# A transformer stack's round in a new order: products with the values in four parts, query scaling on GpSimd, the norm's weights on ScalarE

## The chip, the core and the metric

The kernel runs on one NeuronCore of a Trainium2 chip. The metric is device time in microseconds (us) of the whole program, lower is better. An engine is named as in the profile: PE is TensorE's matmuls, PEld its weight loads, DVE is VectorE, ACT is ScalarE, POOL is GpSimd, SP is SyncE, which issues the DMAs. The program has two stages one after the other. Stage A, an encoder block over 4 x 1024 rows of 128, is not touched. Stage B, a stack of six layers over the same rows, is what the change is about.

## The reference, cut to what matters

```python
# stage B, per layer i; x is (4, 1024, 128), 16 heads of 64, windows of 32 rows
def attn_layer(x, Wqkv, qs, ksc, Wo):
    q, k, v = jnp.split(x @ Wqkv, 3, -1)            # 3 x 1024 columns
    q, k, v = (sh(q), sh(k), sh(v))                 # heads apart
    q = l2norm(q) * qs
    k = l2norm(k) * ksc
    q = q * cos * scale + rotate_half(q) * sin * scale
    k = k * cos * inv + rotate_half(k) * sin * inv
    out = local_attention(q, k, v)                  # each window sees itself and the one before
    return out.transpose(0, 2, 1, 3).reshape(b, n, INNER) @ Wo

def ffn_layer(x, g, bln, W1, b1, W2, b2):
    mu = x.mean(-1, keepdims=True)
    var = ((x - mu) ** 2).mean(-1, keepdims=True)
    xn = (x - mu) / jnp.sqrt(var + 1e-05) * g + bln
    a, gate = jnp.split(xn @ W1 + b1, 2, -1)        # 2 x 341 columns
    return a * jax.nn.gelu(gate, approximate=False) @ W2 + b2

for i in range(6):
    x = attn_layer(shift_tokens(x), ...) + x
    x = ffn_layer(shift_tokens(x), ...) + x
```

## The kernel before

Stage B cuts the 4096 rows into 32 tiles of 128, so six layers are 192 tile steps. It is a software pipeline written out by hand: in round T each engine works on several tiles at once, and the number behind a step's name is how many tiles that step is ahead. Every engine has its own list of steps for a round (`pe_round`, `act_round`, `dve_round`, `pool_round`, `sp_round`), carries it out strictly in the written order, and meets the others through semaphores. `rounds` writes eight rounds out, because the tile's place in its sequence picks tables and buffers: five lead-in rounds, then per layer a loop that runs the eight rounds three times, and a second copy of the eight rounds for the last batch, in which the next layer's weights are loaded. The loop code is therefore long, above all on PE, each of whose float32 products (not the transposes) is two LDWEIGHTS and two MATMUL records in the trace.

The steps that matter here:

- Projections: `project(off, i)` makes the queries (i = 0) or keys (i = 1) of a tile, 1024 columns in the one accumulator PS_QK (L901), `values` the values in PS_MIX (L946). PS_QK is free again when ACT has squared it (L1092) and DVE has read it three times.
- Unit vectors: DVE sums the squares per head (`square_sums`, L1187), POOL raises the 16 sums to -1/2 (`norms`, L1358 and L1360), DVE multiplies PS_QK by the rotary tables (`turn_cos` L1200, `turn_sin` L1210), the two halves are added (queries on POOL, L1367; keys on DVE, L1217), and DVE scales both by the norms (`normed`, L1227). PE transposes them in halves (L998), ACT copies them out (L1115).
- Scores: `masks` (L920) and `scores` (L931), 64 small products of 64 x 32 by 64 x 64 in one row, into PS_ATT. DVE takes the row maximum and subtracts it (`row_max`, L1236 and L1238), ACT exponentiates (L1121), PE transposes the weights (L956), ACT copies (L1127).
- Products with the values: `pv` (L970), again 64 small products, in two calls that stand one behind the other. They read V_WINDOWS, which SP fills from V_ROWS with ten DMAs a round (`spread_v`, L1395 to L1398). DVE divides by the sums (`att_out`, L1260), PE transposes (L984) and multiplies by Wo (`out_project`, L1032), DVE adds the input (`residual`, L1270), SP shifts the rows of MID (L1405, L1407).
- Feed-forward: DVE takes mean and variance (`stats`, L1277 to L1281), POOL the inverse root (`rstd`, L1373), DVE normalises (`xn`, L1287), PE transposes (L1009), DVE applies the norm's weights out of PSUM (`xn_affine`, L1294), PE makes both halves of the hidden layer (`ff_up`, L1019), ACT the gate (L1141), DVE the product (`hidden`, L1304), PE goes down (`ff_down`, L1043), DVE adds (`finish`, L1312).

PS_TR, PS_MIX and PS_ATT are used in turn by several steps, so their order on PE and ACT is bound by who has read them.

Of the kernel before, what the change touches and what calls it, by code (L numbers as in the profile page):

```python
# [776 lines left out]
def stage_b(nc, X, wqkv, wo, w1, w2, b1, b2, lngb, scales, rope, mask, ident, out):  # L777

    ctx = ExitStack()
    with ctx:  # L780
# [6 lines left out]
        def sem(name):  # L787
# [78 lines left out]
        def rounds(e, first, one_round):  # L866

            for T in range(first, 0):
                one_round(T, T % TPB, None)
            with e.Fori(0, DEPTH) as L:  # L870
                with e.Fori(0, BATCH - 1) as b:
                    for r in range(TPB):
                        one_round((L * BATCH + b) * TPB + r, r, None)
                for r in range(TPB):
                    one_round((L * BATCH + (BATCH - 1)) * TPB + r, r, L)
# [8 lines left out]
        def pe_round(e, T, r, L):  # L884

            def project(off, i):

                t, s = T + off, (r + off) % 2
                if i == 0:
                    wait(e, "xsT_ready", t + 1)  # L890
                    wait(e, "turned", 2 * t)
                    if L is not None and r + off == TPB:
                        e.wait_ge(S["q_load"], L * 16 + 32)
                else:
                    wait(e, "turned", 2 * t + 1)
                    if L is not None and r + off == TPB:
                        e.wait_ge(S["kv_load"], L * 16 + 32)
                e.sem_inc(S["pe_step"], 1)
                for j in range(2):
                    col = (2 * i + j) * 512  # L900
                    x = e.matmul(PS_QK[:, 512 * j:512 * j + 512], TILE_T[s][:, :], Wqkv[:, col:col + 512], start=True, stop=True)  # L901
                x.then_inc(S["qk_ps"], 1)

            def enter(off):

                t, s = T + off, (r + off) % 2
                if isinstance(T, int):
                    wait(e, "v_ready", 2 * t)
                wait(e, "gelu_ready", 3 * t - 6)
# [13 lines left out]
            def scores(off):  # L923

                t, s = T + off, (r + off) % 2
                wait(e, "qkT_ready", 4 * t + 4)
                e.sem_inc(S["pe_step"], 1)
                for p in range(PAIRS):
# [726 lines left out]
```

## Time and profile before

| | before |
|---|---|
| timed runs, median of 3 | 6660.79 us (6642.75 to 6661.42) |
| the profiled execution | 6617.36 us |
| its span in the trace | 6614.6 us |
| mean granted clock of PE | 0.903 |
| busy share PE, PEld, DVE, ACT, POOL | 78%, 52%, 78%, 52%, 36% |
| stage B | from about 2380 us to the end, some 64% of the span |

A row of the timeline is one merged group of instructions: its start, its time, engine, line, operation, output <- inputs, count, and in brackets how long the engine had been idle before it and what ended that. "issue" means that the engine waited for nothing that the profile shows.

### The profile page before, as it was taken

How to read it: one execution, taken by the hardware profiler on the slowest of the kernel's cores; microseconds unless marked ns; L12 is line 12 of the kernel's file. 1: busy time of each engine (PE TensorE's matmuls, PEld its weight loads, DVE VectorE, ACT ScalarE, POOL GpSimd, SP SyncE). 2: the span in 40 equal slices, each digit the busy share in tenths (PEclk: the TensorE clock that was granted, in tenths of full speed). 3: DMA queues.
4: the chain of work that ended last, by engine and by line, in shares of the span. 5: the costliest groups of instructions: out<-in, count | busy, mean ns of one | idle time of the engine just before them, and what ended most of it. 6: DMA issues, size and time to landing. Idle time of an engine off the chain costs nothing.

```text
span 6614.6 us, 191105 instructions
## 1 busy us (share of the span) xinstructions
PE 5148.7 (78%) x76690; PEld 3438.1 (52%) x76885; DVE 5147.0 (78%) x8424; ACT 3466.0 (52%) x5388; POOL 2411.6 (36%) x2366
## 2 busy tenths in 40 slices
PE   6856875786587558888888888888888888888887
PEld 2244134224413436666666666666666666666665
DVE  5676768566676868888888888888888888888888
ACT  3571464257146425555555555555555555555555
POOL 1050013004001334444444444444444444444444
PEclk8897798689779889999999999999999999999999
DMA  1000000000000022222222222222222222222223
GB/s 41 10 2 17 10 4 1 20 10 1 15 10 6 1 56 58 58 55 71 56 53 57 65 61 57 56 65 63 53 57 59 68 58 55 55 73 52 57 58 80
DMA packets 261734, 281.45 MB, mean 43 GB/s; under 512 B 132171, under 2 KB 147493, under 8 KB 259878
## 3 DMA queue, kind: packets, MB, share of 16 engines
q1 hardware_dynamic: 260902, 269.26, 15.9%
q8 instruction: 656, 10.75, 0.7%
q14 instruction: 176, 1.44, 0.1%
HBM read 36.93 MB, written 8.39 MB: 7 GB/s over the span
## 4 chain that ended last, share of the span: by engine, by line
PE 24%; DVE 14%; issue 11%; POOL 9%; DVEq 4%; ACT 2%; POOLq 1%; DMA 0%; SPq 0%; ACTq 0%
PE b_PS_QK L901 6%; POOL b_TURN_COS L1367 3%; POOL b_INV_NORM L1360 3%; PE b_PS_TR L998 3%; DVE b_ATT_OUT L1260 2%; DVE b_TURN_COS L1200 2%; PE b_PS_MIX L1032 2%; PE b_PS_ATT L931 2%; POOL b_RSTD L1373 2%; PE b_PS_ATT L970 2%; DVE b_SQUARE_SUM L1187 2%; PE b_PS_MIX L1019 2%; PE b_PS_MIX L946 2%; DVEq L1258 2%; DVE b_ROW_SUM L1248 2%
## 5 line engine op out<-in xcount | busy, mean ns | idle before, releaser
L1360 POOL TENSOR_TENSOR b_INV_NORM<-b_SQUARE_SUM,b_NHALF 128x16 f32<-128x16 f32 x391 | 1148.1, 2936 | 57.5
L901 PE MATMUL b_PS_QK<-b_Wqkv,b_TILE_T 128*128 128x512 f32 x1564 | 825.6, 651 | 129.0 <-DVE b_TURN_COS L1200 105.2
L628 DVE TENSOR_REDUCE a_MAX_HALF<-a_PS_MAX 128x1 f32<-128x512 f32 x1024 | 642.9, 684 | 246.2 <-PE a_PS_MAX L288 227.6
L498 ACT ACTIVATE a_PROBS_T<-a_PS_WIDE 128x1024 f32<-128x1024 f32 x512 | 513.0, 1025 | 549.9 <-PE a_PS_WIDE L310 546.9
L1358 POOL TENSOR_SCALAR b_SQUARE_SUM<-b_SQUARE_SUM 128x16 f32<-128x16 f32 x391 | 98.9, 253 | 1856.2 <-DVE b_SQUARE_SUM L1187 1856.2
L1121 ACT ACTIVATE b_PROBS<-b_SHIFTED 128x1024 f32<-128x1024 f32 x194 | 205.0, 1057 | 849.0 <-DVE b_SHIFTED L1238 849.0
L288 PE MATMUL a_PS_MAX<-a_K_PACK,a_Q_PACK 64*128 64x512 bf16 x1024 | 430.4, 442 | 181.2 <-DVE a_MAX_HALF L628 164.7
L1092 ACT ACTIVATE b_SQUARES<-b_PS_QK 128x1024 f32<-128x1024 f32 x391 | 401.7, 1027 | 258.3 <-PE b_PS_QK L901 258.3
L1187 DVE TENSOR_REDUCE b_SQUARE_SUM<-b_SQUARES 128x16 f32<-128x1024 f32 x391 | 466.0, 1192 | 90.5 <-ACT b_SQUARES L1092 90.3
L1210 DVE TENSOR_TENSOR b_TURN_SIN<-b_PS_QK,b_ROPE 128x512 f32<-128x512 f32 x782 | 499.6, 680 | 0.7
L271 PE MATMUL a_PS_MAX<-a_PROBS_T,a_IDENT_BF 128*128 128x128 bf16 x5120 | 317.5, 223 | 233.5 <-DVE a_PROBS_T L547 233.5
L998 PE MATMUL b_PS_TR<-b_IDENT,b_UNIT_QK 128*128 128x128 f32 x3120 | 486.1, 291 | 15.5 <-issue 13.9
L1227 DVE TENSOR_TENSOR b_UNIT_QK<-b_TURN_COS,b_INV_NORM 128x1024 f32<-128x1024 f32 x390 | 477.9, 1225 | 25.0 <-POOL b_TURN_COS L1367 4.7
L901 PEld LDWEIGHTS b_PS_QK<-b_Wqkv,b_TILE_T 128*128 128x128 f32 x1564 | 281.2, 200 | 395.0 <-issue 380.1
L473 ACT ACTIVATE a_PROBS_T<-a_HIDDEN_T,a_SIGN_BIAS 128x1024 bf16<-128x1024 uint16 x384 | 436.5, 1139 | 94.8 <-DVE a_HIDDEN_T L572 51.8
L931 PE MATMUL b_PS_ATT<-b_K_T,b_Q_T 64*32 64x64 f32 x24832 | 329.6, 232 | 198.2 <-issue 197.3
L1200 DVE TENSOR_TENSOR b_TURN_COS<-b_PS_QK,b_ROPE 128x1024 f32<-128x1024 f32 x391 | 475.1, 1215 | 0.4
L970 PE MATMUL b_PS_ATT<-b_V_WINDOWS,b_PROBS_T 64*32 64x64 f32 x24832 | 334.2, 228 | 179.5 <-issue 173.4
L1367 POOL TENSOR_TENSOR b_TURN_COS<-b_TURN_COS,b_TURN_SIN 128x1024 f32<-128x1024 f32 x195 | 457.9, 2348 | 3.1 <-DVE b_TURN_SIN L1210 3.1
L207 POOL TENSOR_SCALAR a_SIGN_STEP<-a_SIGN_SUM 128x1 f32<-128x1 f32 x168 | 47.6, 284 | 1121.2 <-ACT a_PROBS_T L473 1113.6
L1236 DVE TENSOR_REDUCE b_ROW_MAX<-b_PS_ATT 128x16 f32<-128x1024 f32 x194 | 237.6, 1225 | 259.0 <-PE b_PS_ATT L931 252.5
L271 PEld LDWEIGHTS a_PS_MAX<-a_PROBS_T,a_IDENT_BF 128*128 128x128 bf16 x5120 | 295.6, 100 | 255.1 <-DVE a_PROBS_T L547 255.1
(204 smaller groups left out, 11353.6 us busy)
## 6 DMA issues: line engine op xcount, KB each, us to landing
b_V_WINDOWS<-b_V_ROWS SPq DMA_DIRECT2D x1170, 128.0 KB
b_V_WINDOWS<-b_V_ROWS SPq DMA_DIRECT2D x780, 64.0 KB
b_Wqkv<-wqkv_dram SPq DMA_DIRECT2D x7, 1024.0 KB, 5.1
b_SHIFTED_IN<-b_H SPq DMA_DIRECT2D x197, 32.0 KB
b_SHIFTED_IN<-b_H SPq DMA_DIRECT2D x197, 31.8 KB
b_MID<-b_MID SPq DMA_DIRECT2D x194, 31.8 KB
parts_dram<-a_QK_PARTS SPq DMA_DIRECT2D x24, 256.0 KB, 2.5
a_Q_PACK<-parts_dram SPq DMA_DIRECT2D x384, 16.0 KB
```

The lines of the kernel that those rows point to most:

```text
L271: x = e.matmul(PS_MAX[t // 3][:, P * (t % 3):P * (t % 3) + P], IDENT_BF[:, :], IS_ABOVE[:, t, P * c:P * c + P], start=(c == 0), stop=(c == ...
L498: e.activation(PROBS_T[:, u % 8, :], PS_WIDE[u % 2][:, :], ACT.Exp, scale=AD ** -0.5).then_inc(S["exp"], 1)
L628: e.tensor_reduce(MAX_HALF[:, a, qt, h:h + 1], PS_MAX[h][:, :], AX.X, ALU.max).then_inc(S["mx_red"], 1)
L901: x = e.matmul(PS_QK[:, 512 * j:512 * j + 512], TILE_T[s][:, :], Wqkv[:, col:col + 512], start=True, stop=True)
L970: x = e.matmul(PS_ATT[WIN * w:WIN * w + WIN, 512 * h + DH * p:512 * h + DH * p + DH], PROBS_T[64 * h:64 * h + 64, p, WIN * w:WIN * w + WIN ...
L998: x = e.transpose(PS_TR[hb][:, P * j:P * j + P], UNIT_QK[:, i, c:c + P], IDENT[:, :])
L1187: e.tensor_reduce(SQUARE_SUM[:, i, :], SQUARES[:, i, :].rearrange("p (h d) -> p h d", d=DH), AX.X, ALU.add)\
L1200: return e.tensor_tensor(TURN_COS[:, i, :].rearrange("p (h d) -> p h d", d=DH), PS_QK[:, :].rearrange("p (h d) -> p h d", d=DH), ROPE[:, 2 ...
L1210: x = e.tensor_tensor(t2[:, :, WIN * hf:WIN * hf + WIN], v[:, :, WIN * (1 - hf):WIN * (1 - hf) + WIN], ROPE[:, 2 * i + 1, tp, WIN * hf:WIN ...
L1227: e.tensor_tensor(UNIT_QK[:, i, :].rearrange("p (h d) -> p h d", d=DH), TURN_COS[:, i, :].rearrange("p (h d) -> p h d", d=DH), INV_NORM[:, ...
L1360: e.tensor_tensor(INV_NORM[:, i, :], SQUARE_SUM[:, i, :], NHALF[:, :], ALU.pow).then_inc(S["rn_ready"], 1)
L1367: e.tensor_tensor(TURN_COS[:, i, :], TURN_COS[:, i, :], TURN_SIN[:, i, :], ALU.add).then_inc(S["summed"], 1)
```

## The change

The stack's rounds are written out anew. Query products now run three tiles ahead, attention's second half one and the feed-forward part zero (before: four, two and one). Everything else is the same computation on the same tiles:

- The 64 products with the values stand in four parts of 16, with a query transpose, the norm's transpose, the hidden layer and the next tile's entry between them. The scores are also cut in four calls, but these stand directly behind each other. The keys' two projection halves are apart, with the values' second half and `ff_down` between them; the values' first half stands in the next round.
- `normed` of the queries is POOL's, behind its own addition. `xn_affine` is ACT's, as one activation with scale and bias. DVE has neither.
- Semaphores are split by queries and keys and by half, and more waits stand where a buffer is reused.
- SP puts the loads of the next layer behind the round's other DMAs: queries' weights in round 4 of the last batch (before: 3), keys' and values' in round 5 (before: round 4, as its first action), Wo in 6, the hidden weights in 7. The feed-forward part checks its weights with a counter of its own layer in round 0.
- The lead-in's pipeline is one tile shorter.

GpSimd's list, before. UNIT_QK is not written here:

```order
L1367 TENSOR_TENSOR b_TURN_COS<-b_TURN_COS,b_TURN_SIN 128x1024
L1373 TENSOR_TENSOR b_RSTD<-b_VAR_EPS,b_NHALF 128x1
L858 REGISTER_ALU
L1358 TENSOR_SCALAR b_SQUARE_SUM<-b_SQUARE_SUM 128x16
L1360 TENSOR_TENSOR b_INV_NORM<-b_SQUARE_SUM,b_NHALF 128x16
```

The same list now, from the queries' inverse norm over the end of a round to the keys' in the next one:

```order
L1464 TENSOR_TENSOR b_INV_NORM<-b_SQUARE_SUM,b_NHALF 128x16
L1471 TENSOR_TENSOR b_TURN_COS<-b_TURN_COS,b_TURN_SIN 128x1024
L859 REGISTER_ALU
L1485 TENSOR_TENSOR b_UNIT_QK<-b_TURN_COS,b_INV_NORM 128x1024
L1477 TENSOR_TENSOR b_RSTD<-b_VAR_EPS,b_NHALF 128x1
L1462 TENSOR_SCALAR b_SQUARE_SUM<-b_SQUARE_SUM 128x16
L1464 TENSOR_TENSOR b_INV_NORM<-b_SQUARE_SUM,b_NHALF 128x16
```

The queries' norm, addition and scaling now stand in one row ahead of the next round's root of the variance.

PE's list around the products with the values, before (a count is of products in the code):

```order
L956 MATMUL b_PS_TR<-b_IDENT,b_PROBS 128x128 x8
L858 REGISTER_ALU
L1009 MATMUL b_PS_MIX<-b_IDENT,b_NORMED 128x128
L858 ISA
L970 MATMUL b_PS_ATT<-b_V_WINDOWS,b_PROBS_T 32x64 x64
L998 MATMUL b_PS_TR<-b_IDENT,b_UNIT_QK 128x128 x4
```

And now:

```order
L1001 MATMUL b_PS_ATT<-b_V_WINDOWS,b_PROBS_T 32x64 x16
L1045 MATMUL b_PS_TR<-b_IDENT,b_UNIT_QK 128x128 x4
L1060 MATMUL b_PS_MIX<-b_IDENT,b_NORMED 128x128
L1045 MATMUL b_PS_TR<-b_IDENT,b_UNIT_QK 128x128 x4
L1001 MATMUL b_PS_ATT<-b_V_WINDOWS,b_PROBS_T 32x64 x16
L1080 MATMUL b_PS_MIX<-b_NORMED_T,b_W_UP 128x128 x2
L1080 MATMUL b_PS_MIX<-b_NORMED_T,b_W_UP 85x128
L1080 MATMUL b_PS_MIX<-b_NORMED_T,b_W_UP 128x128 x2
L1080 MATMUL b_PS_MIX<-b_NORMED_T,b_W_UP 85x128
L1001 MATMUL b_PS_ATT<-b_V_WINDOWS,b_PROBS_T 32x64 x16
```

One row of 64 small products became rows of 16 (the fourth follows behind the entry's transpose); `scores`, L931 before and L942 now, is still one row of 64.

SP's list in round 5 of the last batch now, where the keys' and values' weights are fetched:

```order
L1516 DMA b_V_WINDOWS<-b_V_ROWS 32x512
L1523 DMA b_MID<-b_MID 127x64
L1525 DMA b_MID<-b_MID 1x16x4
L859 REGISTER_ALU
L1534 ISA
L1534 DMA b_SHIFTED_IN<-b_H 128x64
L1535 ISA
L1535 DMA b_SHIFTED_IN<-b_H 127x64
L1537 ISA
L1537 DMA b_SHIFTED_IN<-b_H 1x16x4
L1582 ISA
L1582 DMA b_Wqkv<-wqkv_dram 128x2048
```

The load now stands behind the shift of MID, which waits for `residual`; before, it stood ahead of round 4's ten value DMAs.

The core of the diff:

```diff
@@ pe_round
-                for p in range(4 * hb, 4 * hb + 4):
+                for p in (2 * part, 2 * part + 1):
@@ act_round
+            def xn_affine(off):
+                t = T + off
+                wait(e, "xnT_ps", t + 1)
+                e.activation(NORMED_T[:, :], PS_MIX[0][:, 3 * P:], ACT.Identity, scale=LN_GB[:, 0:1], bias=LN_GB[:, 1:2])\
+                    .then_inc(S["xnT_ready"], 1)
@@ act_round, the order
+                square(2, 1)
+                copy_p(1, 0)
+                copy_p(1, 1)
+                copy_v(2, 0)
+                copy_v(2, 1)
+                xn_affine(0)
+                gates(0)
+                leave_first(3)
+                keys_before(2)
+                copy_qk(2, 0, 0)
+                copy_qk(2, 0, 1)
+                square(3, 0)
+                copy_o(1, 0)
+                copy_o(1, 1)
+                copy_qk(2, 1, 0)
+                copy_qk(2, 1, 1)
                 exps(2)
@@ dve_round, the order
+                stats(0)
+                row_sum(1)
+                square_sums(2, 1)
+                xn(0)
+                new_tables(2, 1)
+                turn_sin(2, 1)
+                turn_cos(2, 1).then_inc(S["k_turned"], 1)
+                sum_inverse()
+                add_turned(1)
+                att_out(1)
+                normed(2, 1)
+                hidden(0)
+                square_sums(3, 0)
+                new_tables(3, 0)
+                turn_sin(3, 0)
+                residual(1)
+                turn_cos(3, 0).then_inc(S["q_turned"], 1)
                 row_max(2)
+                finish(0)
@@ pool_round
+            def normed(off, i):
+                t = T + off
+                e.drain()
+                wait(e, "q_tr", 2 * t)
+                e.sem_inc(S["pool_step"], 1)
+                e.tensor_tensor(UNIT_QK[:, i, :].rearrange("p (h d) -> p h d", d=DH),
+                                TURN_COS[:, i, :].rearrange("p (h d) -> p h d", d=DH),
+                                INV_NORM[:, i, :].unsqueeze(2).to_broadcast([P, HEADS, DH]), ALU.mult)\
+                    .then_inc(S["q_normed"], 1)
@@ sp_round
             if L is not None and r == 5:
+                load_kv(e, L)
```

## Rows read from the trace of the kernel before

**Rows 1.** The page: busy time, share of the span, instructions.

```profile
PE 5148.7 (78%) x76690; PEld 3438.1 (52%) x76885; DVE 5147.0 (78%) x8424; ACT 3466.0 (52%) x5388; POOL 2411.6 (36%) x2366
```

**Rows 2.** Timeline, one row of the stack: start us, us, engine, line.

```profile
4299.71 1.23 DVE L1217 TENSOR_TENSOR b_TURN_COS<-b_TURN_COS,b_TURN_SIN 128x1024 f32<-128x1024 f32 x1
...
4305.40 1.54 PE L931 MATMUL b_PS_ATT<-b_K_T,b_Q_T 64*32 64x64 f32 x128
...
4306.87 1.98 PE L901 MATMUL b_PS_QK<-b_Wqkv,b_TILE_T 128*128 128x512 f32 x4
...
4314.65 1.49 PE L1019 MATMUL b_PS_MIX<-b_NORMED_T,b_W_UP 128*128 128x128 f32 x12
...
4318.85 1.23 DVE L1217 TENSOR_TENSOR b_TURN_COS<-b_TURN_COS,b_TURN_SIN 128x1024 f32<-128x1024 f32 x1
```

**Rows 3.** Timeline, DVE: first and last of 194 row maxima.

```profile
2412.70 1.22 DVE L1236 TENSOR_REDUCE b_ROW_MAX<-b_PS_ATT 128x16 f32<-128x1024 f32 x1
...
6582.06 1.23 DVE L1236 TENSOR_REDUCE b_ROW_MAX<-b_PS_ATT 128x16 f32<-128x1024 f32 x1 [0.90 <-PE b_PS_ATT L931]
```

**Rows 4.** Table by stretch; the first line names the columns.

```profile
core 0: us, PE busy (x) PEld busy (x) DVE busy (x) ACT busy (x) POOL busy (x), PEclk, DMA share, GB/s
3200.00:4200.00 1000.00, 843.69 (x15499) 633.11 (x15545) 831.36 (x1200) 560.16 (x920) 473.07 (x276) 0.94 0.23 58
4299.70:4318.80 19.10, 17.27 (x337) 12.84 (x338) 17.95 (x26) 13.04 (x23) 10.28 (x6) 1.00 0.26 66
4328.30:4333.00 4.70, 4.70 (x40) 2.15 (x41) 3.89 (x6) 1.06 (x1) 1.65 (x2) 0.64 0.02 4
```

**Rows 5.** Waits, 2400 to 6600 us: who, releaser, us, times, longest.

```profile
PE b_PS_ATT L931 <- issue: 197.3, 95, 3.0
PE b_PS_ATT L970 <- issue: 173.4, 106, 5.1
```

**Rows 6.** Timeline of PE, the next round's scores and what follows.

```profile
4324.54 1.20 PE L931 MATMUL b_PS_ATT<-b_K_T,b_Q_T 64*32 64x64 f32 x94
...
4328.26 0.54 PE L931 MATMUL b_PS_ATT<-b_K_T,b_Q_T 64*32 64x64 f32 x34 [2.52 <-issue]
...
4328.73 3.23 PE L901 MATMUL b_PS_QK<-b_Wqkv,b_TILE_T 128*128 128x512 f32 x4
```

**Rows 7.** Timeline of PE, products with the values, two rounds later.

```profile
4360.80 0.67 PE L970 MATMUL b_PS_ATT<-b_V_WINDOWS,b_PROBS_T 64*32 64x64 f32 x28 [2.23 <-issue]
```

**Rows 8.** DMA queues, 3200 to 4200 us: packets, MB, share.

```profile
q8 instruction: 137, 2.24, 0.9%
```

**Rows 9.** DMA queues, 4325.5 to 4326.2 us: packets, MB, share.

```profile
q8 instruction: 1, 0.02, 8.3%
```

**Rows 10.** Groups by shape, 2400 to 6600 us: busy us, mean ns, idle before.

```profile
L1227 DVE TENSOR_TENSOR b_UNIT_QK<-b_TURN_COS,b_INV_NORM 128x1024 f32<-128x1024 f32 x390 | 477.9, 1225 | 25.0 <-POOL b_TURN_COS L1367 4.7 <-issue 0.3
L1367 POOL TENSOR_TENSOR b_TURN_COS<-b_TURN_COS,b_TURN_SIN 128x1024 f32<-128x1024 f32 x194 | 455.6, 2348 | 3.1 <-DVE b_TURN_SIN L1210 3.1
L1373 POOL TENSOR_TENSOR b_RSTD<-b_VAR_EPS,b_NHALF 128x1 f32<-128x1 f32 x193 | 306.3, 1587 | 307.1 <-DVE b_VAR_EPS L1281 307.1
L1141 ACT ACTIVATE b_GATE<-b_PS_MIX,b_B_UP 128x128 f32<-128x128 f32 x386 | 121.0, 364 | 305.1 <-PE b_PS_MIX L1019 305.0
L1294 DVE TENSOR_SCALAR b_NORMED_T<-b_PS_MIX,b_LN_GB 128x128 f32<-128x128 f32 x193 | 77.7, 403 | 0.7 <-PE b_PS_MIX L1009 0.7
```

**Rows 11.** Timeline, from the keys' or queries' square sum to POOL's addition.

```profile
4302.93 1.20 DVE L1187 TENSOR_REDUCE b_SQUARE_SUM<-b_SQUARES 128x16 f32<-128x1024 f32 x1
...
4304.73 2.93 POOL L1360 TENSOR_TENSOR b_INV_NORM<-b_SQUARE_SUM,b_NHALF 128x16 f32<-128x16 f32 x1
...
4307.63 2.35 POOL L1367 TENSOR_TENSOR b_TURN_COS<-b_TURN_COS,b_TURN_SIN 128x1024 f32<-128x1024 f32 x1
```

**Rows 12.** Timeline of SP's queue, the first DMA behind the residual.

```profile
4304.43 0.65 SPq L1405 DMA_DIRECT2D b_MID<-b_MID  x1
```

**Rows 13.** The page, DMA issues: count, KB each, median us to landing.

```profile
b_Wqkv<-wqkv_dram SPq DMA_DIRECT2D x7, 1024.0 KB, 5.1
```

More of the change, by code:

```diff
@@ L864, in parity_count, with rounds @@
             return tile * (per_tile // 2) + (per_tile - per_tile // 2 * side)
-        def rounds(e, first, one_round):
-            for T in range(first, 0):
-                one_round(T, T % TPB, None)
+        def rounds(e, one_round):
+            for T in range(-5, 0):
+                one_round(T, T % TPB, None, None)
             with e.Fori(0, DEPTH) as L:
@@ L1023, in out_project @@
-            def out_project(off):
-                t = T + off
-                if L is not None and r + off == TPB:
-                    e.wait_ge(S["a_load"], L * 16 + 32)
-                for hb in range(2):
-                    wait(e, "ot_ready", 2 * t + (hb + 1))
-                    e.sem_inc(S["pe_step"], 1)
-                    for j in range(4 * hb, 4 * hb + 4):
-                        x = e.matmul(PS_MIX[1][:, 0:P], ATT_OUT_T[:, j, :], Wo[:, j, :], start=(j == 0), stop=(j == 7))
-                x.then_inc(S["wo_ps"], 1)
+                if i == 1:
+                    wait(e, "xnT_ready", t + 1)
@@ L1035, in ff_down @@
             def ff_down(off):
                 t = T + off
-                if L is not None and r + off == TPB:
-                    e.wait_ge(S["down_load"], L * (16 * 3) + 2 * (16 * 3))
+                if layer is not None and r == 0:
+                    e.wait_ge(S["down_load"], layer * 48 + 48)
+                wait(e, "hp_ready", t + 1)
+                if isinstance(T, int):
+                    wait(e, "xnT_ready", t + 1)
+                    wait(e, "v_ready0", (t + 2) + 1)
                 wait(e, "hp_ready", t + 1)
@@ new lines, in pe_round @@
+            if deep(3):
+                project(3, 0, 0)
+                project(3, 0, 1)
+            if deep(1):
+                o_transposes(1, 0)
+                o_transposes(1, 1)
+            if deep(2):
+                qk_transposes(2, 1, 0)
+                qk_transposes(2, 1, 1)
+            if deep(1):
+                out_project(1, 0)
+                out_project(1, 1)
+            if deep(2):
+                masks(2)
+                scores(2, 0)
+                scores(2, 1)
+                scores(2, 2)
+                scores(2, 3)
@@ L1080, in act_round @@
+            if deep(3):
+                project(3, 1, 0)
+                values(3, 1)
+            if deep(0):
+                ff_down(0)
+            if deep(3):
+                project(3, 1, 1)
         def act_round(e, T, r, L):
@@ L1565, in _ @@
             tables(e, 1)
-            rounds(e, -4, lambda T, r, L: dve_round(e, T, r, L))
+            rounds(e, lambda T, r, L, layer: dve_round(e, T, r, L))
             e.drain()
```

416 lines of the change are left out of this document (221 added, 195 removed).

## The prediction

> **What bounds the kernel now.** I read the table by stretch first, then one round of the timeline, then the waits. PE and DVE are each busy 78% of the span [rows 1], so no single engine explains it. In stage B a round means the distance between two row maxima: (6582.06 - 2412.70) / 193 = 21.60 us [rows 3]. One undisturbed round, from one key addition to the next, takes 4318.85 - 4299.71 = 19.14 us [rows 2], and DVE is busy 17.95 of 19.10 us in it, with PE at 17.27 and full clock (1.00, which is 2.4 GHz) [rows 4]. What is not busy on DVE are seams between dependent steps. So an undisturbed round is DVE's, and the mean round is 21.60 - 19.14 = 2.46 us longer: over 192 rounds 472 us that belong to something else.
>
> The waits name it. PE stands still with no releaser in the middle of its rows of small products: 197.3 us in 95 places in `scores` and 173.4 us in 106 places in `pv` [rows 5]. One such place: 94 of 128 records of the scores ran, then nothing for 2.52 us, then the other 34 [rows 6]. No semaphore stands inside that row of the code. In the stretch around its start the DMA queues show one packet of the instruction queue [rows 9]. From 3200 to 4200 us there are 137 such packets of 2.24 MB / 137 = 16 KB for 15499 + 15545 records of PE, one for some 230 records [rows 4, 8]. I read this as code running out: 128 small products and their 128 weight loads are a whole packet's worth of instructions used up in 1.54 us [rows 2], faster than the next packet comes. The wait costs again behind itself: in the following 4.7 us the mean granted clock is 0.64, a mixture of 1.2 and 2.4 GHz, and the projection that takes 1.98 us at full clock takes 3.23 [rows 2, 4, 6]. Together 197.3 + 173.4 = 371 of the 472 us are such waits; about 100 are mostly the lower clock.
>
> **The change, part by part.** Sums are in us of the profiled execution.
>
> 1. *DVE loses two steps.* `normed` of the queries, 1.23, and `xn_affine`, 0.40 [rows 10]. DVE's round falls from 19.14 to about 17.5.
>
> 2. *POOL gets the scaling, and a loop closes over it.* The product has the size of its addition, 2.35 [rows 10]; I take 2.35. Its bounds: below, 1.23, what DVE needs; above, 5, because POOL takes 2.93 for only 16 columns of a power [rows 11] and its time is plainly not a matter of columns alone, and the product has an operand repeated over 64 columns. Queued behind it is the next round's `rstd`, for which DVE's `xn` waits, and behind `xn` the rest of DVE. The loop: on DVE from `xn` over key turn, addition, `att_out`, `normed`, `hidden` to the queries' square sum: six full-width passes at 1.225 [rows 10] and about 1.3 for the small steps, 8.6; square sum's end to POOL's addition 4307.63 - 4302.93 - 1.20 = 3.50 [rows 11]; addition 2.35; product 2.35; `rstd` 1.59; seams 0.2. Sum 18.6. With an allowance of 0.1, 18.7 replaces 19.14: -0.44 x 192 = **-84**. Of DVE's gain of 1.6, then, 1.1 is given to POOL.
>
> A second loop runs over PE: row maximum, subtraction, exponential (two passes of 1.23 and one of about 1.06 on ACT, with seams 3.7) against a key projection, half of the values and `ff_down` on PE (3.5). It fits, and gives about 17.7 for the round.
>
> 3. *`xn_affine` on ACT.* Nearest row: the gate, same size, with bias, 364 ns [rows 10]. ACT is busy 13.04 of 19.10 [rows 4]. It stands ahead of the gates' table load; PE has two transposes and a part of `pv` in the meantime: **0**, without that cover at most 0.4 x 192 = 77.
>
> 4. *`pv` in four parts.* The 256 records still run, but between 64 of them stand 1.2 us of transposes, then 1.49 us of the hidden layer [rows 2], then the entry and a semaphore. A packet's worth of this region now lasts 3 us or more, where it lasted 1.6. The wait of 2.23 [rows 7] or, at the mean, 173.4 / 106 = 1.64 should shrink to a rest of at most 0.7, in a third of the places: 106 x 0.7 / 3 = 25. So -173 + 25 = **-148**. Bounds: 0 and -173.
>
> 5. *Scores stay one row.* Their 95 waits of 2.08 [rows 5] stay. But an undisturbed round would be POOL's (18.7) and a disturbed one is PE's and DVE's (17.6 + wait), so each wait first uses up 1.0. I take two thirds of that, since a wait that falls early in the loop finds less: 95 x 1.0 x 2/3 = **-63**. Bounds 0 and -95.
>
> 6. *Clock.* Fewer waits, fewer stretches at 1.2 GHz. Of the 100 us a quarter: **-25**.
>
> 7. *Weights of keys and values.* SP issues them in round 5 behind MID's shift, which waits for `residual`, some 13.5 us into the round; two DMAs like the one at 0.65 [rows 12] and three more are 3.5 in all, and landing takes 5.1 [rows 13]: ready at about 22. PE wants them for `project(3, 1)` at about 15, in the same round. It waits 7, and `values`, `ff_down` and the next round's transposes are queued behind it. 7 x 6 = +42; the hidden weights, issued at the end of round 7, hold the norm's transpose for about 1: +6. **+48**. Before, this load stood a round ahead of its use.
>
> 8. *Lead-in.* One round fewer: **-15**. MID's shift has 4 us to land before `stats`, no wait.
>
> Sum: -84 - 148 - 63 - 25 + 48 - 15 = **-287**, so 6617.4 - 287 = 6330 for an execution like the profiled one. The median of the timed runs stands 43 above that execution, so I forecast 6374, rounded to 6375.
>
> On the code waits a rule speaks against term 4: the Trainium skill, "Runtime: NRT & Kernel Launch", section "Instruction fetch mechanics", says that code comes in blocks of 16 KiB or 256 instructions, fetched ahead by the sequencer, and that crossing a block is mostly hidden. The packet size agrees with the 16 KB here; "mostly hidden" does not agree with 2.52 us inside a row of products. By that rule the waits have another cause and the parts bring nothing; that is the first rival.
>
> **Rivals.**
>
> *A. The code waits stay.* PE's program is as long as before, so as many packets are needed, and a wait may merely move to another step. For it: only the place of the waits is known, and most rounds have one. Against it: they stand in the two dense rows and almost nowhere else. Then terms 4 and 6 are 0: -114, **6547**.
>
> *B. POOL's loop does not bind*, because its product or the handing over is shorter. Then all rounds are DVE's at 17.6: another 1.1 x 192 = 211, less the 63 already counted: -435, **6225**. For it only that POOL's durations are rough.
>
> *C. Slower: POOL's scaling is much more than its addition.* Every us above 2.35 lengthens the loop of term 2 by the same. From 18.7 to today's mean of 21.6 it takes 2.9 us, so from a product of about 5.2 on the kernel is slower; at 6 us the loop is 22.35, (22.35 - 21.60) x 192 + 33 = +177 and **6838**. For it: 2.93 for sixteen columns. Against it: the addition reads and writes just as much in 2.35.
>
> **How the numbers follow.** Forecast 0.60, A 0.18, B 0.08, C 0.07; 0.07 for a floor that lands between forecast and before because several seams are longer than I took them. The likeliest is the forecast, 6375. The range takes in A and leaves out B and C and what lies between: 6260 to 6580; its lower end is the forecast with terms 4 and 5 at their bounds (-57) and POOL's loop 0.3 us shorter in each round (-58). A measurement of this kernel can tell about 0.3%, 20 us, from no change. Faster by more than that: forecast, A, B and part of the rest, 0.87; within it 0.05; slower 0.08.
>
> **What would show it.** Waits of PE on "issue": gone or below 40 us in the parts of `pv`, still about 200 us in `scores`. A round's distance of row maxima: mean near 20.2, undisturbed 18.7. In undisturbed rounds DVE's `xn` waits for POOL's RSTD; if it doesn't, term 2 is wrong. POOL's product near 2.35; above 5 is C. Once a layer PE waits about 7 us ahead of a key projection for a DMA. If the waits in `pv` only move to other steps, A holds and the code reading needs another look.

## The result, and the profile of the changed kernel

| | before | changed |
|---|---|---|
| timed runs, median | 6651.77 us (6627.58 to 6661.42, 4 runs) | 6786.34 us (6769.97 to 6797.07, 4 runs) |
| the profiled execution | 6617.36 us | 6797.07 us |
| its span | 6614.6 us | 6795.2 us |

The ratio is 1.0191, 95% interval 1.0167 to 1.0216: 1.9% slower. The forecast was 6375 us, the range 6260 to 6580; both the sign and the range missed.

The spans alone mix two things. Stage A is the same code in both kernels, yet the stack's first transpose starts at 2386.1 us in the trace of before and at 2444.1 us in this one. In the traces of the twelve experiments it starts anywhere from 2379 to 2458. PE's mean granted clock up to that start goes with it: 0.83 before, 0.81 changed, 0.80 in the trace that starts at 2458. I therefore give, beside each ratio of timed runs, the **stack time**: the span minus that start. It is 4228.5 us before and 4351.2 us changed: 122.7 us longer. It comes from one execution of each kernel, the profiled one, so the ratios of the timed runs stay the measure, and the stack time says where a difference lies.

The page of the changed kernel, to set beside [rows 1], and its chain that ended last by engine:

```profile
PE 5194.4 (76%) x76487; PEld 3271.0 (48%) x76681; DVE 4874.4 (72%) x8015; ACT 3511.7 (52%) x5562; POOL 2575.8 (38%) x2556
...
PE 38%; issue 9%; DVE 8%; ACT 8%; DVEq 1%; DMA 0%; SPq 0%; ACTq 0%; POOL 0%; POOLq 0%
```

DVE has 273 us less to do, where 1.63 x 192 = 313 were planned, and PE 46 us more. The work in all did not get longer; something waits. The waits from 2400 us on, those that grew and those that the prediction named (who, releaser, us, times, longest):

```profile
ACT L1221 <- DVE b_SHIFTED L1349: 1096.4, 191, 7.2
DVE b_ATT_OUT L1371 <- PE b_PS_ATT L1001: 332.3, 186, 3.4
PE b_PS_TR L985 <- ACT b_PROBS L1221: 319.5, 187, 2.2
ACT L1245 <- PE b_PS_MIX L1080: 269.4, 192, 2.6
PE b_PS_MIX L918 <- ACT b_GATE L1245: 266.5, 192, 1.4
DVE b_ROW_SUM L1359 <- ACT b_PROBS L1221: 234.3, 170, 1.6
PE b_PS_ATT L942 <- issue: 66.1, 59, 1.8
PE b_PS_QK L904 <- DMA b_Wqkv<-wqkv_dram: 60.1, 6, 10.3
PE b_PS_ATT L1001 <- issue: 0.6, 2, 0.3
```

Read from the bottom. The waits that the prediction read as waits for code [rows 5] have shrunk: 173.4 us at `pv` became 0.6, 197.3 at the scores became 66.1. The six waits for the keys' weights are there, 10 us each where I had 7. New in this size are waits of PE for ACT, in nearly every round: for the probabilities 319.5 us, where they were 24.8, and for the gates 266.5, where they were 1.7. And two rows have something odd: "ACT L1221" and "ACT L1245" name no tile. What waits there is not the activation. The timeline of ACT in an undisturbed round:

```profile
4299.84 1.28 ACT L1221 ACT_TABLE_LOAD   x1 [5.45 <-DVE b_SHIFTED L1349]
4301.13 1.06 ACT L1221 ACTIVATE b_PROBS<-b_SHIFTED 128x1024 f32<-128x1024 f32 x1
...
4307.20 1.28 ACT L1245 ACT_TABLE_LOAD   x1 [1.31 <-PE b_PS_MIX L1080]
4308.49 0.87 ACT L1245 ACTIVATE b_GATE<-b_PS_MIX,b_B_UP 128x128 f32<-128x128 f32 x3
...
4320.68 1.28 ACT L1221 ACT_TABLE_LOAD   x1 [5.34 <-DVE b_SHIFTED L1349]
4321.98 1.06 ACT L1221 ACTIVATE b_PROBS<-b_SHIFTED 128x1024 f32<-128x1024 f32 x1
```

ACT idles for 5.34 us, its input comes, and only then does it load the table of the exponential for 1.28 us, twice a round in all with the gates' table. In the kernel before the same two loads ran inside the idle time:

```profile
4305.08 1.28 ACT L1121 ACT_TABLE_LOAD   x1
4309.54 1.06 ACT L1121 ACTIVATE b_PROBS<-b_SHIFTED 128x1024 f32<-128x1024 f32 x1 [3.17 <-DVE b_SHIFTED L1238]
...
4313.91 1.28 ACT L1141 ACT_TABLE_LOAD   x1
4315.51 0.87 ACT L1141 ACTIVATE b_GATE<-b_PS_MIX,b_B_UP 128x128 f32<-128x128 f32 x3 [0.32 <-PE b_PS_MIX L1019]
```

The program says why. ACT's list of the changed kernel (numbers are places in it, in brackets what an instruction waits for), then that of before:

```
461 L1221 ACT_TABLE_LOAD [waits b_sub_ready]
462 L1221 ACTIVATE b_PROBS<-b_SHIFTED 128x1024 [waits b_pt_ps]
469 L1245 ACT_TABLE_LOAD [waits b_up_ps1]
470 L1245 ACTIVATE b_GATE<-b_PS_MIX,b_B_UP 128x128 [waits b_hp_ready]
```

```
489 L1121 ACT_TABLE_LOAD
490 L1121 ACTIVATE b_PROBS<-b_SHIFTED 128x1024 [waits b_sub_ready]
```

`b_sub_ready` and `b_up_ps1` tell that the input is there. The diff gives `exps` and `gates` one more wait each, for a buffer that had come free long before. In these lists, with one wait the activation carries it and the load ahead of it carries none; with two, the load carries the one that is written last, which in the changed code is the one for the input. So a wait that never waits moved the other wait ahead of the load.

The undisturbed round shows what this costs. DVE's row maxima of the changed kernel:

```profile
4297.23 1.23 DVE L1347 TENSOR_REDUCE b_ROW_MAX<-b_PS_ATT 128x16 f32<-128x1024 f32 x1 [0.37 <-PE b_PS_ATT L942]
4318.08 1.23 DVE L1347 TENSOR_REDUCE b_ROW_MAX<-b_PS_ATT 128x16 f32<-128x1024 f32 x1 [0.40 <-PE b_PS_ATT L942]
4338.89 1.23 DVE L1347 TENSOR_REDUCE b_ROW_MAX<-b_PS_ATT 128x16 f32<-128x1024 f32 x1 [0.37 <-PE b_PS_ATT L942]
```

4338.89 - 4318.08 = 20.81 us, against 19.14 [rows 2]. All 194 row maxima, first and last:

```profile
2470.51 1.22 DVE L1347 TENSOR_REDUCE b_ROW_MAX<-b_PS_ATT 128x16 f32<-128x1024 f32 x1
...
6777.42 1.23 DVE L1347 TENSOR_REDUCE b_ROW_MAX<-b_PS_ATT 128x16 f32<-128x1024 f32 x1 [1.06 <-PE b_PS_ATT L942]
```

The mean round is (6777.42 - 2470.51) / 193 = 22.32 us, against 21.60 [rows 3]. Above the undisturbed round lie 1.51 us, where it was 2.46. Half of the plan worked: the disturbances fell by 0.95 us a round. But the undisturbed round grew by 1.67, where I wanted 0.44 less.

### The profile page after: what moved, and what is told of

It is laid out like the page before. It is cut to its first block, busy times and chain, and to the rows that moved or that the text cites. A ratio compares the mean times of both kernels' runs of the same rounds, so it can differ in the third digit from the quotient of the medians.

```text
span 6795.2 us, 190755 instructions
## 1 busy us (share of the span) xinstructions
PE 5194.4 (76%) x76487; PEld 3271.0 (48%) x76681; DVE 4874.4 (72%) x8015; ACT 3511.7 (52%) x5562; POOL 2575.8 (38%) x2556
## 4 chain that ended last, share of the span: by engine, by line
PE 38%; issue 9%; DVE 8%; ACT 8%; DVEq 1%; DMA 0%; SPq 0%; ACTq 0%; POOL 0%; POOLq 0%
PE b_PS_QK L904 7%; PE b_PS_TR L1045 6%; PE b_PS_MIX L1098 5%; PE b_PS_ATT L942 4%; DVE b_SHIFTED L1349 3%; DVE b_ROW_MAX L1347 3%; PE b_PS_ATT L1001 3%; PE b_PS_TR L985 3%; ACT b_PROBS L1221 3%; PE b_PS_MIX L1080 3%; PE b_PS_ATT L1016 3%; ACT b_GATE L1245 2%; PE b_PS_MIX L966 2%; ACT L1221 2%; PE b_PS_ATT L927 1%
## 5 line engine op out<-in xcount | busy, mean ns | idle before, releaser
L904 PE MATMUL b_PS_QK<-b_Wqkv,b_TILE_T 128*128 128x512 f32 x1560 | 865.8, 660 | 83.0 <-DMA b_Wqkv<-wqkv_dram 60.1
L1221 ACT ACT_TABLE_LOAD x192 | 246.3, 1283 | 1102.5 <-DVE b_SHIFTED L1349 1102.5
L1371 DVE TENSOR_TENSOR b_ATT_OUT<-b_PS_ATT,b_SUM_INV 128x1024 f32<-128x1024 f32 x193 | 236.4, 1225 | 332.8 <-PE b_PS_ATT L1001 332.3
L1045 PE MATMUL b_PS_TR<-b_IDENT,b_UNIT_QK 128*128 128x128 f32 x3104 | 461.3, 282 | 5.8 <-DVE b_UNIT_QK L1338 2.3
L985 PE MATMUL b_PS_TR<-b_IDENT,b_PROBS 128*128 128x128 f32 x1544 | 205.2, 276 | 319.5 <-ACT b_PROBS L1221 319.5
L966 PE MATMUL b_PS_MIX<-b_Wqkv,b_TILE_T 128*128 128x512 f32 x778 | 406.9, 605 | 1.9 <-issue 1.9
L1359 DVE TENSOR_REDUCE b_ROW_SUM<-b_PROBS 128x16 f32<-128x1024 f32 x193 | 235.4, 1220 | 234.3 <-ACT b_PROBS L1221 234.3
L1485 POOL TENSOR_TENSOR b_UNIT_QK<-b_TURN_COS,b_INV_NORM 128x1024 f32<-128x1024 f32 x195 | 370.9, 1902 | 62.2 <-issue 62.2
```

The costliest lines, as they stand in the source:

```text
L966: e.matmul(PS_MIX[h][:, :], TILE_T[s][:, :], Wqkv[:, 2 * INNER + 512 * h:2 * INNER + 512 * h + 512], start=True, stop=True).then_inc(S["v_ ...
L1045: x = e.transpose(PS_TR[hb][:, P * j:P * j + P], UNIT_QK[:, i, c:c + P], IDENT[:, :])
L1221: e.activation(PROBS[:, :, :, :], SHIFTED[:, :, :, :], ACT.Exp, scale=QK_SCALE).then_inc(S["p_ready"], 1)
```

## The experiments

**Theory T**: the two table loads behind their waits are on the path, 2 x 1.28 = 2.57 us a round, and the rest of the change is a gain. **Rival O**: the new order of PE and POOL's scaling are slow in themselves, and the loads fill time that another chain takes anyway.

### 1 to 4. The table loads

```diff
             def exps(off):
...
-                wait(e, "pt_ps", 2 * t)
                 wait(e, "sub_ready", t + 1)
+                wait(e, "pt_ps", 2 * t)
...
             def gates(off):
...
-                wait(e, "hp_ready", t)
                 wait(e, "up_ps1", t + 1)
+                wait(e, "hp_ready", t)
```

> The changed kernel with the two waits of exps and the two of gates written in the other order, nothing else. In the changed kernel's program each of ScalarE's two table loads of a round holds the wait that comes last (sub_ready, up_ps1), so it starts only when its input is there; here it holds the other wait, which was met long before. Theory T (the two table loads of 1.28 us stand on the path, 2 x 1.28 = 2.56 us of the 20.85 us round): the round falls to about 18.4 us, the time by 192 x 2.4 = 460 us to about 6330 us (6260 to 6420), and below the kernel before. Rival O (the new order of TensorE's row and GpSimd's scaling are slow in themselves): the loads only fill time that another chain takes as well, time at least 6700 us. The waits of PE L985 on b_PROBS (319.5 us) and of PE L918 on b_GATE (266.5 us) fall to under 100 us each under T.

> The changed kernel with only the waits of exps in the other order: the Exp table is loaded ahead of the wait for the shifted scores, the Gelu table still behind the wait for ff_up. Theory T: the round falls by 1.28 us, 192 x 1.28 = 246 us, to about 6540 us (6500 to 6600), if the two loads lie one after the other on one chain. If the Exp load alone stood on the chain and the Gelu load beside it: about 6330 as in the first run. Rival O: above 6700.

> The changed kernel with only the waits of gates in the other order: the Gelu table is loaded ahead of the wait for ff_up, the Exp table still behind the wait for the shifted scores. Theory T: 246 us less, about 6540 us (6500 to 6600). If the Gelu load is covered by the fourth part of pv and by what follows: within 20 us of 6786. Rival O: above 6700.

The fourth puts the same fault into the kernel before:

```diff
             def exps(off):
...
+                wait(e, "pt_ps", 2 * t)
                 wait(e, "sub_ready", t + 1)
...
             def gates(off):
...
+                wait(e, "hp_ready", t)
                 wait(e, "hg_ps", 2 * t + 1)
```

> The kernel before with one more wait, long met, ahead of the wait of exps (the probabilities' transposes of the tile before) and of gates (the hidden values of the tile before), so that its two table loads too are started only when their inputs are there. Theory T: the kernel before loses what the changed one lost. Its VectorE is at work for 17.95 of 19.14 us, so up to 1.2 us of the two times 1.28 could be taken up: 192 x 1.4 to 192 x 2.5 us, 6920 to 7130 us, most likely 7000. Rival O: the loads cost nothing anywhere, within 30 us of 6652.

| | median, us | ratio to before (95%) | stack time, us |
|---|---|---|---|
| before, on this chip | 6674.43 | | (4228.5) |
| 1, both loads early | 6309.58 | 0.946 (0.9432 to 0.9488) | 3857.2 |
| 2, Exp load early | 6598.02 | 0.9899 (0.9868 to 0.993) | 4169.0 |
| 3, Gelu load early | 6524.67 | 0.9772 (0.9741 to 0.9802) | 4073.9 |
| 4, before with late loads | 6854.36 | 1.0274 (1.0243 to 1.0305) | 4381.1 |

T holds and O falls. Exchanging two pairs of lines, with every wait still there, takes 4351.2 - 3857.2 = 494 us off the stack, which is 192 rounds x 2 loads x 1.286 us. By the ratios of the timed runs it is (1.0191 - 0.946) x 6651.77 = 486 us, so the agreement does not hang on the profiled execution, which in run 1 was the fastest of five. Alone the exchanges bring 182 and 277 us, together 459. In an undisturbed round each is worth a whole load: two row maxima of run 2 stand 19.47 us apart, two of run 3 19.57, some 1.3 below the 20.81 of the changed kernel and 1.3 above the 18.22 of run 1. What the single exchanges lack or have too much against half of 494 us lies in the disturbed rounds.

```profile
4101.74 1.22 DVE L1347 TENSOR_REDUCE b_ROW_MAX<-b_PS_ATT 128x16 f32<-128x1024 f32 x1 [0.37 <-PE b_PS_ATT L942]
4121.21 1.23 DVE L1347 TENSOR_REDUCE b_ROW_MAX<-b_PS_ATT 128x16 f32<-128x1024 f32 x1 [0.37 <-PE b_PS_ATT L942]
...
4104.66 1.23 DVE L1347 TENSOR_REDUCE b_ROW_MAX<-b_PS_ATT 128x16 f32<-128x1024 f32 x1 [0.37 <-PE b_PS_ATT L942]
4124.23 1.23 DVE L1347 TENSOR_REDUCE b_ROW_MAX<-b_PS_ATT 128x16 f32<-128x1024 f32 x1 [0.40 <-PE b_PS_ATT L942]
```

The first run's ACT, and two of its row maxima:

```profile
4215.43 1.28 ACT L1245 ACT_TABLE_LOAD   x1
4216.72 0.87 ACT L1245 ACTIVATE b_GATE<-b_PS_MIX,b_B_UP 128x128 f32<-128x128 f32 x3
...
4223.65 1.28 ACT L1221 ACT_TABLE_LOAD   x1
```

```profile
4208.09 1.23 DVE L1347 TENSOR_REDUCE b_ROW_MAX<-b_PS_ATT 128x16 f32<-128x1024 f32 x1 [0.39 <-PE b_PS_ATT L942]
...
4226.31 1.23 DVE L1347 TENSOR_REDUCE b_ROW_MAX<-b_PS_ATT 128x16 f32<-128x1024 f32 x1 [0.40 <-PE b_PS_ATT L942]
```

The undisturbed round is 18.22 us. What bounds it now, in the table by stretch (columns as in [rows 4]):

```profile
4208.09:4226.31 18.22, 17.64 (x339) 12.39 (x340) 16.67 (x25) 12.46 (x21) 11.11 (x8) 1.00 0.26 66
```

PE is busy 17.64 of 18.22 us: it has become PE's round. Of its waits for ACT, both fell as T wanted, that for the gates to nothing, and that for the probabilities to 68.9:

```profile
PE b_PS_TR L985 <- ACT b_PROBS L1221: 68.9, 169, 1.2
```

Run 4 is the counter-proof: the kernel before became slower too, by 180 us of the median and 153 us of the stack. It fell short of the 6920 us that was the lower end of what I expected. That is 0.8 us a round of the 2.57. PE waits here as well, 196.4 us for the probabilities and 194.7 for the gates, but the old order has room for most of it: its undisturbed round is DVE's, and PE idles 19.10 - 17.27 = 1.8 us of it [rows 4]. The same fault costs three times as much in the order that packs PE tightly.

On the price of a switch, the load's row says 1.28 us (1283 ns at the mean), and the activation starts 1.29 us behind the load's start (4299.84 to 4301.13). The Trainium skill, "ScalarE: Activation LUTs", section "What ACT_TABLE_LOAD costs", gives 1283 ns for the load and a drain of about 1380 ns with it, 2.66 us for every switch. The first number agrees to the digit; the second is not seen here: not in the 1.286 us that a load was worth at the mean of the two, nor ahead of the load, which in run 1 starts at 4215.43, 0.02 us behind the activation before it.

### 5 to 8. The parts of the change, undone one by one on the repaired kernel

5: the four parts of `pv` stand in one row again, at the first part's place:

```diff
             if deep(1):
                 pv(1, 0)
+                pv(1, 1)
+                pv(1, 2)
+                pv(1, 3)
             if deep(2):
                 qk_transposes(2, 0, 0)
```

> The first run's kernel (the changed kernel with both table loads started early, 6310 us) with the four parts of pv put together again where the first part stood, so that its 128 small products run in one row as in the kernel before. Fourth term of the prediction: the waits for code at pv (173.4 us in the kernel before, 0.6 us in the changed one) come back, and most of them reach the time: 192 x 0.6 = 115 us more, 6425 us (6380 to 6480). Rival: VectorE's full row takes them up, and the output of pv is there earlier in the other rounds: within 30 us of 6310.

6: `normed` of the queries leaves POOL, and DVE's row has it behind `stats(0)`:

```diff
             if deep(0):
                 stats(0)
+            if deep(2):
+                normed_q(2)
             if deep(1):
                 row_sum(1)
```

> The first run's kernel with the scaling of the queries back on VectorE (behind the variance, ahead of the row sums of the probabilities), GpSimd without it. An undisturbed round of the first run's kernel is 18.22 us, with VectorE idle for about 1.2 us of it in three short waits. If VectorE bounds it: 1.23 us more a round, 192 x 1.23 = 236 us, 6545 us (6480 to 6560). If TensorE's row bounds it: the idle time takes up most, under 60 us more.

7: `xn_affine` leaves ACT, and DVE has it behind the first half of the keys' turn:

```diff
                 turn_sin(2, 1)
+            if deep(0):
+                xn_affine(0)
+            if deep(2):
                 turn_cos(2, 1).then_inc(S["k_turned"], 1)
```

> The first run's kernel with the layer norm's weights applied by VectorE again (0.40 us, behind the first half of the keys' rotation), ScalarE without it (0.46 us). If VectorE bounds: 192 x 0.40 = 77 us more, 6387 us (6350 to 6410). If not: within 20 us of 6310.

8: the load of the keys' and values' weights goes ahead of the round's spreading of V:

```diff
+            if L is not None and r == 5:
+                load_kv(e, L)
             if deep(2):
                 spread_v(2)
...
-            if L is not None and r == 5:
-                load_kv(e, L)
```

> The first run's kernel with the load of the next layer's key and value weights put ahead of that round's spreading of V in SyncE's row, instead of behind it, the shift of the residual and the next input. The wait of TensorE L904 on b_Wqkv (61.4 us in 6, 10.3 each) goes to under 10 us in all. Theory: the time falls by 40 to 60 us, to about 6260. Rival: another wait of the same round takes its place: within 15 us of 6310.

On their chip the kernel before took 6626.0 us, so the first run's kernel would take 6626 x 0.946 = 6268.

| | median, us | ratio to before (95%) | stack time, us (against 3857.2) |
|---|---|---|---|
| 5, pv in one row | 6625.95 | 0.9995 (0.9948 to 1.0041) | 4223.0 (+366) |
| 6, queries on DVE | 6467.97 | 0.976 (0.9721 to 0.9798) | 4070.9 (+214) |
| 7, norm's weights on DVE | 6289.82 | 0.9484 (0.945 to 0.9518) | 3896.7 (+40) |
| 8, weights earlier | 6175.46 | 0.9323 (0.9284 to 0.9363) | 3787.2 (-70) |

Run 5 cost three times what I expected, 366 us for 115. Its waits and a piece of PE's timeline tell that two things come together:

```profile
ACT b_NORMED_T L1249 <- PE b_PS_MIX L1060: 405.5, 192, 4.6
DVE b_SQUARE_SUM L1297 <- ACT b_SQUARES L1180: 358.9, 192, 6.7
...
PE b_PS_ATT L1001 <- issue: 138.4, 87, 2.4
...
PE b_PS_MIX L918 <- ACT b_GATE L1241: 106.6, 164, 0.9
```

```profile
4188.17 1.57 PE L1080 MATMUL b_PS_MIX<-b_NORMED_T,b_W_UP 128*128 128x128 f32 x12 [0.21 <-ACT b_NORMED_T L1249]
4190.45 0.30 PE L918 MATMUL b_PS_MIX<-b_IDENT,b_SHIFTED_IN 128*128 128x128 f32 x1 [0.72 <-ACT b_GATE L1241]
4191.21 1.96 PE L904 MATMUL b_PS_QK<-b_Wqkv,b_TILE_T 128*128 128x512 f32 x4 [0.46 <-ACT b_TILE_T L1172]
```

The waits for code are back (138.4 us in 87), as term 4 says. Beside them PE now waits 0.72 us for the gates and 0.46 for the tile's copy, which the third and the fourth part of `pv` had filled. The norm's transpose too comes later, behind all four parts, and ACT waits for it 405.5 us, where it was 68.2 in run 1. The query projection comes later by all this, and DVE waits for its squares 358.9 / 192 = 1.87 us a round. The waits for code themselves are 138 of the 366 us at most, so the larger share seems to be the parts' worth as filler between steps that wait for ACT; what the waits cost behind themselves this run does not tell apart.

Run 6: 214 us, 1.11 of DVE's 1.23 us a round. So the scaling on POOL is worth having; with it on DVE the undisturbed rounds are 19.05 to 19.5 us, not far from the old 19.14. Run 7: 40 us of the stack, half of what a round bounded by DVE alone would give; its undisturbed round is 18.44 us (row maxima at 4121.09 and 4139.53) for 18.22, so DVE had 0.2 us of room. The timed runs cannot tell this run from the first (0.9484 and 0.946, with overlapping intervals). Run 8: the wait on b_Wqkv is gone from the list, and so is most of DVE's wait for `ff_down`, queued on PE behind it (85.5 us in the first run, 19.1 here). It gained 70 us of stack time for the 61 us of the wait, more than the 40 to 60 expected. This is the fastest kernel of the study, 6.8% below the kernel before. The 366, 214 and 40 us of runs 5 to 7 are more together than the 371 that the repaired kernel has gained: what one part is worth depends on the others being there.

### 9 to 12. Single parts, on the kernel before or doubled

9 and 10 cut `pv` in the kernel before (`pv(2, part)` is a quarter of the row; 10 has the second quarter where 9 has the second pair, the third behind `ff_up`, the fourth behind the next four transposes):

```diff
             if deep(2):
                 pv(2, 0)
                 pv(2, 1)
             if deep(3):
                 qk_transposes(3, 0, 0)
+            if deep(2):
+                pv(2, 2)
+                pv(2, 3)
             if deep(1):
                 ff_up(1)
```

> The kernel before with pv's 128 small products in two rows of 64, the first four transposes of the queries between them, nothing else. The waits for code of PE L970 (173.4 us in 106) should at least halve, to under 90 us, since the code is then asked for over a longer stretch. Fourth term of the prediction (173.4 x 0.85 = 148 us of the time for waits that vanish whole): with half of them gone 75 us less, about 6580 us where the kernel before has 6655 (6500 to 6620). Rival: they are hidden by VectorE's full row, within 20 us of the kernel before.

> The kernel before with pv in four parts of 32, between them four transposes of queries, ff_up and four more transposes, nothing else. The waits for code at pv go to under 10 us in all (prediction: 148 us of the time). The last part ends about 2.5 us later in an undisturbed round, and VectorE, which starts L1260 1.0 us after pv's end there and is at work for 17.95 of 19.14 us, would wait up to 1.5 us a round for it: 192 x (1.5 - 0.8 to 0.95) = 100 to 130 us more than the kernel before, about 6760 us. Rival: VectorE's slack takes the delay up and the 148 us show whole, about 6510 us.

11 makes POOL's product in the repaired kernel twice:

```diff
                 wait(e, "q_tr", 2 * t)
+                e.tensor_tensor(UNIT_QK[:, i, :]...)
+                e.drain()
                 e.tensor_tensor(UNIT_QK[:, i, :]...)
```

> The first run's kernel with GpSimd's product of the queries made twice (the same product into the same place), 1.9 us more of GpSimd's time a round. The prediction held GpSimd's loop to be what bounds a round (18.7 us). If that is so: 1.9 x 192 = 365 us more, 6675 us where the kernel before has 6655. If TensorE's and VectorE's rows bound it and GpSimd waits 1395 us in all for the sums of squares: up to 1.9 us a round later are the queries only, which TensorE transposes about 2 us after the product's end: between 0 and 100 us more, most likely 40, about 6335 us.

12 moves only the queries' scaling in the kernel before, with the semaphore that tells that it is done, from DVE's row to POOL's behind `rstd(1)`:

```diff
             if deep(1):
                 rstd(1)
             if deep(3):
+                normed(3, 0)
                 norms(3, 1)
```

> The kernel before with the scaling of the queries moved to GpSimd, behind RSTD, nothing else: VectorE 1.23 us a round less, GpSimd 1.9 us more. By the prediction's first two terms (GpSimd's loop at 18.7 us against 19.14): 84 us less, about 6570 us. If GpSimd's loop doesn't bind: VectorE's row allows 17.9 us and TensorE's, with its 1.8 us of waits in the undisturbed round, 17.4, so 0.95 x 192 = 180 us less, about 6475 us. If the queries come too late for their transposes (they are needed 2.3 us after RSTD's end): no gain, 6655 us or above.

(The row of `pv` has 64 products in the code, 128 records in the trace; the expectations count records.)

| | median, us | ratio to before (95%) | stack time, us |
|---|---|---|---|
| before, on this chip | 6601.52 | | (4228.5) |
| 9, two rows | 6564.93 | 0.995 (0.9933 to 0.9966) | 4175.7 (-53) |
| 10, four parts | 6898.37 | 1.0443 (1.0417 to 1.0469) | 4512.1 (+284) |
| 11, product twice | 6422.48 | 0.9734 (0.9718 to 0.975) | 4033.3 (+176 to run 1) |
| 12, queries on POOL | 6520.61 | 0.9885 (0.9867 to 0.9904) | 4132.0 (-97) |

Run 9: the waits for code at `pv` fell from 173.4 us to 126.1 in 101 places, less than the half that I expected, and the median by 37 us for the 75 expected; rows of 64 records with 0.5 us between them still run out. Run 10 took them away:

```profile
DVE b_ATT_OUT L1266 <- PE b_PS_ATT L971: 422.8, 189, 5.0
...
PE b_PS_ATT L985 <- DVE b_ATT_OUT L1266: 235.1, 191, 1.4
...
PE b_PS_ATT L931 <- issue: 127.2, 58, 3.4
...
PE b_PS_ATT L971 <- issue: 14.4, 25, 2.1
```

159 us of waits less at `pv` and 70 less at the scores, and still 284 us slower, where I had expected 100 to 130: DVE now waits 2.2 us a round for the end of `pv`, and an undisturbed round takes 21.2 us (row maxima at 4233.28 and 4254.50) instead of 19.14. Splitting a row pays only where the order around it lets its consumer come later. In the changed kernel it does: there POOL has the queries, `att_out` stands behind the keys' addition, and DVE waits 97 us in all for it (run 1).

Run 11: of the second product's 1.92 us a round, 176 / 192 = 0.92 reach the time. That lies between both expectations, 365 us if POOL's loop bound and at most 100 if not. At the mean POOL's loop had 1.0 us of room, so it does not bound the repaired kernel, and it is the next thing to bind. In this run DVE's `xn` waits for RSTD, which it never did in the changed kernel:

```profile
DVE b_NORMED L1398 <- POOL b_RSTD L1477: 181.3, 133, 1.5
...
PE b_PS_TR L1045 <- POOL b_UNIT_QK L1489: 120.3, 124, 1.0
```

Run 12: 81 us of the median, 97 of the stack. The forecast for DVE's relief with POOL's load set against it had been 84. That does not prove POOL's loop: the product takes 1.90 us here too, RSTD 0.56, and what bounds this round was not tested. The waits for code stayed (185.1 and 189.2 us).

That these waits are for code was only argued so far: PE stands still inside a row with no semaphore. The times of the packets in the traces bear it out. Behind 2400 us the trace of before has 146 stops of more than 1 us inside the two rows, 73 in each. In each of the 146 a packet of the queue q8 had ended 1.19 to 1.58 us ahead of the moment at which PE went on; in the changed kernel it is so in each of the 45 that are left. The stop of [rows 6] is one: its packet ran from 4325.88 to 4326.81 [rows 9], and PE went on at 4328.26. A moment picked at random has a packet's end at such a distance in 6 cases of 100.

## Why the prediction was wrong

The step that failed is the sentence behind term 2, "A second loop runs over PE: ... It fits, and gives about 17.7 for the round", together with term 3, where ACT "stands ahead of the gates' table load". Both took for granted that the two table loads stay where the old trace has them, in ACT's idle time; for the exponential that sentence counts "one of about 1.06 on ACT" and no load. The diff's added waits in `exps` and `gates` moved both behind the input. With the Exp load the loop from scores to probabilities is 1.28 us longer, with the Gelu load the one from `ff_up` to the next entry; run 1 took 494 us off by undoing just that. Those 4351.2 - 3857.2 us are more than the whole miss of 6786 - 6375 = 411. The instruction list of the changed kernel would have shown it: the load that had no wait now has one.

Point by point, from the stack time. The forecast was -287; the repaired kernel measured 3857.2 - 4228.5 = -371, and with the loads +494 gives +123.

- **Terms 1 and 2, the undisturbed round.** Forecast 18.7 us, repaired 18.22, changed 20.81. DVE's relief was nearly right in size (17.95 to 16.67 us of an undisturbed round, 1.28 for 1.63). POOL's loop was not the bound: the product takes 1.90 us, where I took 2.35, RSTD 0.56 for 1.59, and `xn` doesn't wait for RSTD. I had said that this would prove term 2 wrong, and it does. Rival B's premise holds in the repaired kernel, its 17.6 us doesn't, since PE's 17.64 us of work with its seams stops the round at 18.2.

```profile
L1485 POOL TENSOR_TENSOR b_UNIT_QK<-b_TURN_COS,b_INV_NORM 128x1024 f32<-128x1024 f32 x195 | 370.9, 1902 | 62.2 <-issue 62.2
L1477 POOL TENSOR_TENSOR b_RSTD<-b_VAR_EPS,b_NHALF 128x1 f32<-128x1 f32 x192 | 107.6, 560 | 155.1 <-DVE b_VAR_EPS L1392 154.1
```

- **Term 3.** The activation itself (0.46 us) costs ACT's row nothing; moved back to DVE it costs 40 us (run 7). The term failed only in the table load behind it.
- **Terms 4 to 7, what lies above an undisturbed round.** Forecast -148 - 63 - 25 + 48 = -188; measured (1.51 - 2.46) x 192 = -182. That the sum agrees is luck in part, since its parts do not. The waits at `pv` went whole (0.6 us, not 25). Those at the scores fell to 66.1 us, where I had them stay near 200 and let only their cost shrink. How much of either reached the time was not measured by itself, nor was term 6, the clock. Rival A, that waits only move to other steps, is refuted: `pv` and scores had 371 us and now have 67, with 643 packets of q8 against 656. By the rule from the Trainium skill, "Runtime: NRT & Kernel Launch", section "Instruction fetch mechanics", that crossing a block of code is mostly hidden, the parts would have brought nothing; the changed kernel agrees with it for rows of 32 records (0.6 us of waits), and the old kernel's rows of 128 (371 us) and run 9's of 64 (126 us) do not. The weights cost 60 us of waits for 48.
- **Term 8, lead-in.** Right: -15. From the stack's start to the first row maximum and from the last one to the end lie 26.6 + 32.5 us before and 26.5 + 17.8 changed, 15 us less in all.
- **Rival C** (slower through POOL's product) had the sign right for a reason that isn't there: the product is faster than the addition, not slower.

None of the rivals held the cause. Each asked what a moved instruction costs; none asked what an instruction does that stands in no line of the code, when the waits around it change.

## What to carry to other kernels

When a diff adds a wait to a step of ScalarE that switches its table, look in the instruction list at which instruction carries which wait: the table load must stand free, or carry the wait that is met early, and the order in which two waits are written decided that in every program here. Read what an inserted instruction hides behind, not only what the written ones do. And a split row of small products is as much filler for steps that wait on another engine as it is a cure for code waits; whether it pays depends on how late its consumer may come.

## What the runs showed of the hardware

- A table load of 1283 ns that carries the wait for its input costs what the round has no room for: 1.3 us each in an undisturbed round of the changed kernel, 0.8 us a round for both in the kernel before (run 4). Where it carries no late wait it ran in ACT's idle time, and the activation then began as soon as its input was there (0.32 us and 3.17 us behind the load in the kernel before). One wait more, long met, in each of two steps made 2.57 us of a round's difference.
- The waits for code at the scores fell although their row was left as it was: 197.3 us to 66.1, and in run 10, where only `pv` was cut, to 127.2. They stand at fixed places of the code. Sorted by the eight rounds of the loop, which come 24 times each, the stops of over 0.3 us at the scores of before are in three rounds (24, 23 and 24 times), 6 times in a fourth and never in the other four; in the changed kernel two of the three keep theirs (21 and 24), shorter, and the third has 6. So both what runs ahead of a dense row and where the code's blocks end may count; neither was tested by itself.
- GpSimd's root of one column takes 1587 ns in the kernel before and 558 to 561 ns in every kernel where the product with the inverse norms stands on GpSimd, also in run 12, where the same addition runs ahead of it. With the product back on DVE (run 6) it takes 1595 ns again. The product with an operand repeated over 64 columns takes 1902 ns, the addition of the same size 2348. Why, the traces do not show.
- Stage A, unchanged, ends up to 79 us apart in the traces of the fourteen kernels (the stack begins at 2379 to 2458 us). The three that begin behind 2440 us had a mean granted clock of 0.80 to 0.81 up to there, the others 0.82 to 0.83. So effects of under 1% of this kernel are better read from the part of the trace that was changed.
